# Softmax denominators in an attention stage: more tiles merged by adding transfers, fewer added on GpSimd and summed on TensorE, the total taken later

## The diff under test

For all tasks but the last: tile 14 goes from TensorE's sums to GpSimd's additions; six pairs of tiles are merged by transfers instead of four, the first of them before GpSimd's first addition; GpSimd makes eight additions instead of nine, in a new order. The total is taken, inverted, turned back and projected at later tiles of the next task. The last task keeps its tiles and its order.

```diff
@@ -1058,7 +1058,7 @@
     NMAX = KT * QB
     LEAD = 2
     SLOTS = 8
-    TOTAL_AT, INVERT_AT, BACK_AT, OUT_AFTER, PROJECT_AT = 2, 3, 5, 3, 11
+    TOTAL_AT, INVERT_AT, BACK_AT, OUT_AFTER, PROJECT_AT = 5, 6, 8, 3, 13
     ROWS = 3 * DH
     NEG = ROWS + 2
 
@@ -1081,19 +1081,19 @@
 
 
     def by_pe(g):
-        return [14, 15] if g < TASKS - 1 else [11, 12, 13, 14, 15]
+        return [15] if g < TASKS - 1 else [11, 12, 13, 14, 15]
 
 
 
     def merged(g):
-        return [(2, 3), (5, 6), (8, 9), (11, 12)][:4 if g < TASKS - 1 else 3]
+        return [(0, 1), (3, 4), (5, 6), (8, 9), (10, 11), (12, 13)] if g < TASKS - 1 else [(2, 3), (5, 6), (8, 9)]
 
     def merge_after(g):
 
-        return {1: 0, 3: 1, 4: 2, 6: 3} if g < TASKS - 1 else {1: 0, 3: 1, 4: 2}
+        return {0: 0, 1: 1, 2: 2, 3: 3, 5: 4, 6: 5} if g < TASKS - 1 else {1: 0, 3: 1, 4: 2}
 
     def by_pool(g):
-        return [0, 1, 4, 2, 7, 5, 10, 8] + ([13, 11] if g < TASKS - 1 else [])
+        return [2, 0, 3, 7, 5, 8, 10, 14, 12] if g < TASKS - 1 else [0, 1, 4, 2, 7, 5, 10, 8]
 
     NADD = len(by_pool(0)) - 1
 
@@ -1532,9 +1532,13 @@
                         pool.dma_start(probs[:, first % RING, :], probs[:, second % RING, :],
                                        accum_op=ALU.add).then_inc(sem(f"merged{p}"), 16)
 
+                    if 0 in merge_after(g):
+                        merge(merge_after(g)[0])
                     for n in range(1, len(by_pool(g))):
                         kt = by_pool(g)[n]
                         made(kt)
+                        if n == 1:
+                            made(by_pool(g)[0])
                         for p, (first, second) in enumerate(merged(g)):
                             if kt == first:
                                 pool.wait_ge(sem(f"merged{p}"), 16 * (g + 1))
```

## What the kernel has to compute

```python
attn = jnp.einsum('bhqd,bhkd->bhqk', q, k) * scale
attn = jax.nn.softmax(attn, axis=-1)
attn_out = jnp.einsum('bhqk,bhkd->bhqd', attn, v)
...
out = jnp.einsum('bnm,om->bno', xm, o_w[:m, :m]) + o_b[:m]
outs.append(out + x[:, sl, :])
```

## Baseline

| | |
|---|---|
| median of 3 runs | 1740.23 us (1736.19 to 1746.01) |
| profiled execution, its own time / span | 1742.02 us / 1739.5 us |
| busy share of TensorE, VectorE, ScalarE, GpSimd | 94%, 71%, 52%, 58% |
| TensorE's share of the chain that ended last | 47% |
| mean granted clock of TensorE | 0.952 |

### One profiled run, no edit

One profiled execution on the slowest core, in us unless ns is written; L12 is line 12 of the kernel. 1 busy time (PEld: TensorE's weight loads), 2 busy tenths in 40 slices (PEclk: granted clock), 3 DMA queues, 4 the chain that ended last, 5 costly groups with the idle time before them and its releaser, 6 DMA issues.

```text
span 1739.5 us, 30422 instructions
## 1 busy us (share of the span) xinstructions
PE 1634.6 (94%) x11520; PEld 1068.1 (61%) x11520; DVE 1233.1 (71%) x2988; ACT 907.2 (52%) x1778; POOL 1001.5 (58%) x562
## 2 busy tenths in 40 slices
PE   3699999999999999997499999999999999999997
PEld 3578777888878777875345555555555555555542
DVE  3467777777777777665398888788887887778830
ACT  2344454545445554442106666666665666656664
POOL 6744444433333330100307888978889788886986
PEclk8899999999999999997559999999999999989999
DMA  4213322333333332222454758648686486758342
GB/s 86 33 22 90 76 62 60 65 78 76 76 76 84 76 76 62 62 72 63 117 127 85 180 130 185 130 93 188 135 180 124 94 191 140 174 102 183 89 98 67
DMA packets 102656, 178.45 MB, mean 103 GB/s; under 512 B 29084, under 2 KB 63952, under 8 KB 91600
## 3 DMA queue, kind: packets, MB, share of 16 engines
q0 software_dynamic: 17712, 73.03, 23.0%
q1 hardware_dynamic: 83264, 102.66, 22.3%
q10 hardware_dynamic: 1536, 0.82, 0.3%
HBM read 66.37 MB, written 47.97 MB: 66 GB/s over the span
## 4 chain that ended last, share of the span: by engine, by line
PE 47%; DVE 2%; ACT 1%; DMA 0%; issue 0%; POOLq 0%; ACTq 0%; DVEq 0%
PE ab L1419 15%; PE ab L1365 14%; PE ab L1334 13%; DVE part_max L1568 2%; PE ab L1393 2%; PE ab L1377 2%; PE ab L1348 1%; ACT probs L1492 1%; PE ab L1341 0%; DMA qs<-scr_lo 0%; DVE res L1605 0%; POOLq L1209 0%; ACTq L1500 0%; DVE wide L1584 0%; DVE inv_rows L1590 0%
## 5 line engine op out<-in xcount | busy, mean ns | idle before, releaser
L1568 DVE TENSOR_REDUCE part_max<-ab 128x1 f32<-128x512 f32 x960 | 594.3, 681 | 130.4 <-PE ab L1334 128.2
L1492 ACT ACTIVATE probs<-ab 128x512 f32<-128x512 f32 x960 | 499.6, 602 | 289.3 <-PE ab L1419 285.0
L1542 POOL TENSOR_TENSOR prob_sum<-prob_sum,probs 128x2048 f32<-128x2048 f32 x118 | 549.1, 4653 | 52.0 <-ACT probs L1492 31.8
L122 POOL DMA_INDIRECT emb<-in_emb,idx_blk x256 | 246.5, 963 | 337.5 <-PE tb L445 232.4
L1334 PE MATMUL ab<-ks,qs 96*128 96x512 f32 x960 | 405.8, 436 | 13.9 <-DMA qs<-scr_lo 11.7
L1419 PE MATMUL ab<-qs,ks 98*128 98x512 f32 x960 | 406.9, 430 | 5.0 <-ACT probs L1492 5.0
L1419 PEld LDWEIGHTS ab<-qs,ks 98*128 98x128 f32 x960 | 182.4, 192 | 225.6 <-ACT probs L1492 119.7
L1365 PE MATMUL ab<-probs,vs 128*32 128x512 f32 x1920 | 258.1, 610 | 0.0
L1334 PEld LDWEIGHTS ab<-ks,qs 96*128 96x128 f32 x960 | 191.7, 200 | 75.2 <-DVE part_max L1568 30.4
L379 POOL TENSOR_SCALAR resid<-h,res_scale,shift 128x256 f32<-128x256 f32 x64 | 40.3, 640 | 195.4 <-DVE shift L874 194.8
L1542 POOL TENSOR_TENSOR prob_sum<-probs 128x2048 f32<-128x2048 f32 x15 | 68.6, 4576 | 67.1 <-ACT probs L1492 67.0
(11 more groups left out here) (186 smaller groups left out, 2853.5 us busy)
## 6 DMA issues: line engine op xcount, KB each, us to landing
probs<-probs POOLq DMA_DIRECT2D x59, 1024.0 KB, 7.0
ks<-scr_hi SPq DMA_DIRECT2D x70, 256.0 KB, 6.6
scr_hi<-hi SPq DMA_DIRECT2D x52, 256.0 KB, 3.4
scr_lo<-lo SPq DMA_DIRECT2D x52, 256.0 KB, 3.7
ks<-scr_lo SPq DMA_DIRECT2D x35, 256.0 KB, 6.2
vs<-scr_v SPq DMA_DIRECT2D x35, 256.0 KB, 7.5
scr_v<-v SPq DMA_DIRECT2D x16, 512.0 KB, 3.8
qs<-scr_hi SPq DMA_DIRECT2D x112, 64.0 KB, 7.1
```

Source lines behind the costliest of these rows:

```text
L122: pool.indirect_dma_start(emb[:, par, tile, ECOL[i]:ECOL[i + 1]], None, tables[i], bass.IndirectOffsetOnAxis(ap=idx_blk[:, par, i, tile:ti ...
L1492: act.activation(probs[:, kt % RING, j * 512:j * 512 + 512], score_bank[i % 3][:, :], ACT.Exp, scale=SCALE).then_inc(sem("unit_emptied"), 1)
L1542: pool.tensor_tensor(acc, other, probs[:, kt % RING, :], ALU.add)\
L1568: dve.tensor_reduce(part_max[:, r % 2, qt, j:j + 1], max_bank[i % 3][:, :], AX.X, ALU.max)\
```

## Expected

GpSimd was taken to bound the attention stage from the second task on: 14 x 9.8 = 137 us more, about -7 for the last task, about 15 for longer landings, about +145 us in sum; forecast 1885 us, range 1850 to 1930.

## Measured

Change in run time: +13.7%.

The changed kernel took 1981.64 us (median of 4 runs, 1974.44 to 1984.01) against 1741.72 us of the kernel before beside it: ratio 1.1373, 95% interval 1.1328 to 1.1417. Its profiled execution took 1984.01 us, with a span of 1981.1 us and a mean granted clock of 0.89.

The account below looks back on a forecast made before the run.

Parts of the forecast that it names:

- the ring: Eight tile slots between TensorE and GpSimd; GpSimd can fall behind only a few tiles, then sets the pace: 137 us more.
- Who sets the pace: Attention stage: from the second task on GpSimd, needing 64.3 us per task, limits instead of TensorE with about 54.5.
- The 15 us off TensorE: Attention stage: one single-tile sum of about 1.04 us leaves TensorE in each of 14 tasks, about 15 us.
- GpSimd's chain of 64.3 us per task: GpSimd, one task: additions 37.2, normalising 1.3, uncovered landings 21.0, other issues 1.8, landing left behind additions 3.0 us.
- allowance of 15 us in all for landings longer than the median of 7.0: Adding transfers of the attention stage: landings longer than the median, up to 10.6 us, add about 15 us.
- The three open landings: Transfers (0,1), (3,4) and (10,11), each followed at once by the addition needing it: GpSimd idles 7.0 us each, 21.0 per task.
- The landing left behind a covering addition: GpSimd: some 1.5 us of landing remains behind the one addition covering (8,9) and again (12,13), 3.0 us per task.
- the last task was to give back 7 us: The last attention task keeps its old order and starts a few tiles ahead, about -7 us.
- The other outcome that the prediction named: Attention stage: landings fall into GpSimd's waits for tiles, TensorE stays the limit, about 1725 us; chance of faster 0.03.

## Afterwards

### Why the prediction was right in its cause and wrong in its size

The main cause of the 240 us: after the change GpSimd issues three of six adding transfers directly ahead of the addition that needs them, waits out some 7 us each time, and, through the ring of eight slots, becomes the engine that sets the pace. With the same transfers, additions and sums in an order that puts other work behind each issue, the kernel took 1777.5 us instead of 1981.6, against some 1740 before.

- **Who sets the pace: right.** The forecast was that GpSimd would need more than TensorE's 54.5 us per task and that the ring would hand this on. A task took 71.7 us (54.8 before), score products waited 158.5 us instead of 2.7, ScalarE waited 200.6 us for GpSimd's additions instead of 4.0, and GpSimd found the tiles ready at every issue of a transfer but the first.
- **The 15 us off TensorE for 14 sums of one tile that it no longer makes: right in size, worth nothing here.** Its single-tile sums fell from 29.2 to 14.6 us, while TensorE waited for GpSimd.
- **The forecast of 1885 us, at most 1930: wrong.** The step that failed is the term for the landings in GpSimd's chain of 64.3 us per task, with an allowance of 15 us in all for landings longer than the median of 7.0. The three open landings, with nothing between issue and use, were put at 21.0 us and measured 23.0 from issue to use. The landing left behind a covering addition was put at 3.0 us in sum and measured 8.0; of the 5.0 us more, 4.6 are the last pair, (12,13), with 6.1 us left where 1.5 were forecast, since it was used 11.6 us after its issue on average. Together 7.0 us a task, 14 x 7.0 = 98 us, against the 15 allowed: that is 83 of the 97 us between 1885 and 1981.6. A smaller step failed too: the last task was to give back 7 us, but from its first score product to the end took 76.4 us, 12.6 more than before; why was not separated. One reading was slightly off and changes nothing: 18.2 us, not some 19, lie between the first and the third transfer of the last task, which makes 54.6 us a task.
- **What was overlooked.** The median of 7.0 us came from a kernel in which no adding transfer was issued while the loads of keys, queries and values were. Once GpSimd lags by the whole ring, its last pair flies at the start of the next task, when those loads are issued: in 12 of 14 tasks it met them and was used 10.4 to 14.2 us after its issue, in the two without loads after 7.8 and 7.1. In the task around 1410 us it was 13.84 us, with the DMA engines' share at 1.03. With only a 32nd of the keys and values loaded, so that later tasks compute with what lies in the slots, the pair took 8.6 us and the kernel 1935.9; so these loads account for 46 us, about half of the miss. What the queries and the other loads add was not separated. The Trainium skill, in DMA: Bandwidth & Descriptors, section Issuing engines are not separate DMA queues, says that transfers of all issuing engines run on the same 16 DMA engines and interleave. The trace agrees, with 13.84 us beside the 7.1 us of a pair in the same task that met no loads.
- **The other outcome that the prediction named, TensorE still the limit and 1725 us, was not near.** It needed the open landings to fall into time in which GpSimd would wait for tiles anyway. Even with other work behind every transfer the kernel was 2% slower than before; only with the loads cut as well did it reach 1737.0, level with before. There TensorE went through the 14 changed tasks in 747.8 us instead of 765.5, so a saving shows in the pace; but the last task and the end took 6.2 us more, and the stage began 5.8 us later. An estimate from the traces fits: six landings of 7 us and some 13 us of loads (1285 to 1298 us in the trace before) are 55 us, as long as a whole task of TensorE, where four landings and the loads are 41. That there is no room for all of them one after the other is argued from these sums, not shown.

### What to carry to other kernels

When an engine issues a transfer and later uses its result in program order, count the work that stands between the two, not the engine's busy time: GpSimd was busy for only 57 to 60% of the stage (113.8 to 120.8 us in stretches of 200) and set the pace. Before adding transfers, lay the landings and the other loads of one round side by side; a median landing time holds only where the change leaves them apart. A busy engine that is spared a fiftieth of its work (here 1.04 of 54.5 us) gains nothing if the helper that took the work over has less slack than the landings need.

### What the runs showed of the hardware

- An adding transfer of 1 MB between two tiles landed in 6.9 us at the least and 14.1 at the most in the changed kernel; its median of 7.3 hides that most of the spread lies in one of six places, where it was used 11.6 us after its issue on average, against 7.3 to 7.9 in the other five.
- TensorE stood still for 6.66 us, from 1349.95 to 1356.61 us. Its granted clock was 1.00 until 1351.4, fell during the wait and was 0.50 (the lower of its two levels, 1.2 of 2.4 GHz) from 1352.6 to 1366.1 us, so also for the first 9.5 us of work behind the wait, and 1.00 from 1366.2 us on. What this cost in the changed kernel, where GpSimd was the limit, was not measured. With other work behind every transfer's issue a score product took 436 ns in the mean, against 428 with the loads of keys and values cut as well.
- The Trainium skill, DMA: Bandwidth & Descriptors, section Anatomy of one DMA — SWDGE (gpsimd) path, fits a transfer that GpSimd issues by 2.0 us plus its bytes over 436,000 per us, which gives an estimate of 4.4 us for 1 MB. The measured 6.9 us at the least, for a transfer that adds, decides here.
